# Reordering the end of the recurrence and the start of the nested attention in an eight-sequence transformer kernel

**Trace summary.** How to read it: one execution, slowest core, us unless ns; L and a number is a source line. 1 busy time by engine, 2 the same in 40 slices (tenths; PEclk the granted TensorE clock), 3 DMA queues, 4 the chain that set the end, 5 groups by cost and what they waited for, 6 DMA issues and landing times.

```text
span 3173.7 us, 91724 instructions
## 1 busy us (share of the span) xinstructions
PE 2702.7 (85%) x40004; PEld 1455.6 (46%) x40004; DVE 1822.3 (57%) x3461; ACT 1434.8 (45%) x3155; POOL 649.3 (20%) x700
## 2 busy tenths in 40 slices
PE   3478998789887999789997899878998789987898
PEld 1265434653256423664236642365334753356423
DVE  4454765457753676537655376654766457653364
ACT  1234464445544364343733447344464445544262
POOL 0130221312212121212113122131211312212210
PEclk8699998999899998999989999899988999899998
DMA  3310222112220123201232022311222012220121
GB/s 100 67 23 30 63 78 56 16 52 45 82 51 14 51 50 79 51 13 50 52 88 47 5 71 52 96 23 50 44 78 57 16 51 48 79 48 14 51 44 44
DMA packets 247711, 161.03 MB, mean 51 GB/s; under 512 B 190728, under 2 KB 223752, under 8 KB 241168
## 3 DMA queue, kind: packets, MB, share of 16 engines
q1 hardware_dynamic: 229648, 135.24, 17.2%
q10 hardware_dynamic: 17664, 19.93, 2.6%
HBM read 107.85 MB, written 47.50 MB: 49 GB/s over the span
## 4 chain that ended last, share of the span: by engine, by line
PE 66%; DVE 17%; DMA 6%; issue 5%; ACT 3%; SPq 2%; ACTq 1%; DVEq 0%; POOL 0%
PE bank L991 6%; PE bank L584 5%; PE bank L692 5%; PE bank L1064 4%; PE bank L920 4%; PE bank L711 3%; PE bank L911 3%; PE bank L912 3%; PE bank L979 3%; PE bank L648 3%; DVE mq L1840 2%; PE bank L707 2%; PE bank L678 2%; PE bank L1078 2%; PE bank L750 2%
## 5 line engine op out<-in xcount | busy, mean ns | idle before, releaser
L1328 ACT ACTIVATE arenaB<-bank,arenaB 128x512 f32<-128x512 f32 x512 | 346.9, 685 | 90.3 <-DVE arenaB L1768 84.1
L1768 DVE TENSOR_REDUCE arenaB<-bank 128x2 f32<-128x1024 f32 x256 | 311.4, 1222 | 104.5 <-PE bank L979 104.5
L1537 DVE TENSOR_TENSOR arenaB<-bank,W 128x256 f32<-128x256 f32 x384 | 159.9, 423 | 330.0 <-PE bank L692 323.8
L692 PE MATMUL bank<-arenaB 64*64 64x64 f32 x6144 | 243.7, 231 | 65.5 <-DVE arenaA L1581 51.2
L1482 DVE SCALAR_TENSOR_TENSOR arenaA<-bank,W,arenaA 128x511 f32<-128x511 f32 (+2 forms) x384 | 286.5, 748 | 22.1 <-ACT arenaA L1160 4.0
L991 PE MATMUL bank<-arenaB 128*1 128x512 f32 x1024 | 273.7, 628 | 26.4 <-DVE arenaB L1773 26.4
L1954 POOL TENSOR_TENSOR arenaB<-arenaB,arenaA 128x512 f32<-128x512 f32 x120 | 152.0, 1272 | 617.0 <-DMA arenaA<-comb_scratch 375.1
L711 PE MATMUL bank<-arenaB 64*64 64x64 f32 x6144 | 245.7, 231 | 32.8 <-issue 16.8
L1173 ACT ACTIVATE arenaB<-bank 128x256 f32<-128x256 f32 x384 | 146.9, 385 | 270.1 <-PE bank L711 222.2
L584 PE MATMUL bank<-W 128*128 128x512 f32 x532 | 266.3, 641 | 0.0
L692 PEld LDWEIGHTS bank<-arenaB 64*64 64x64 f32 x6144 | 216.8, 144 | 90.1 <-DVE arenaA L1581 59.0
(11 more groups left out here) (248 smaller groups left out, 5089.6 us busy)
## 6 DMA issues: line engine op xcount, KB each, us to landing
arenaA<-comb_scratch SPq DMA_DIRECT2D x24, 1280.0 KB, 9.1
l_scratch<-arenaB SPq DMA_DIRECT2D x32, 512.0 KB, 2.6
arenaB<-gamma_scratch SPq DMA_DIRECT2D x16, 640.0 KB, 7.9
arenaB<-eg_scratch SPq DMA_DIRECT2D x32, 256.0 KB, 9.3
A<-l_scratch SPq DMA_DIRECT2D x512, 4.0 KB, 1.7
arenaB<-x_scratch SPq DMA_DIRECT2D x512, 4.0 KB
arenaA<-eg_scratch SPq DMA_DIRECT2D x16, 512.0 KB, 7.4
arenaB<-gamma_scratch SPq DMA_DIRECT2D x16, 384.0 KB, 5.6
```

What stands on the lines that cost most here:

```text
L692: mm = pe.matmul(cell(bank, res_half(e, g), q), L[c][s, q, :], T[s, q, :], start=True, stop=True)
L1328: ex = sc.activation(Ering[i % 8], ps[PAIR_BANK[p % 3] + t][:, :], ACT.Exp, bias=mcol[:, i % 8:i % 8 + 1], scale=-1.0, accum_out=zcol[:, i ...
L1537: ve.tensor_tensor(Wm[:, 4 * g:4 * g + 4, :], group(bank, g).rearrange("a (q t) -> a q t", q=4), mask, ALU.mult).then_inc(w_ev.sem, 1)
L1768: ve.tensor_reduce(mcol[:, 2 * (p % 4):2 * (p % 4) + 2], both(bank), AX, ALU.min).then_inc(a_m.sem, 1)
```

**Old kernel.**

- time, median of 3 runs: 3172.46 us (3172.38 to 3176.14)
- the profiled execution: 3175.53 us, span 3173.7 us
- TensorE busy: 2702.7 us, 85% of the span
- VectorE busy: 1822.3 us, 57%
- ScalarE busy: 1434.8 us, 45%
- GpSimd busy: 649.3 us, 20%
- chain that ended last, by engine: PE 66%, DVE 17%, DMA 6%, issue 5%, ACT 3%
- DMA: 247711 packets, 161.03 MB; 190728 packets under 512 B

**Task.**

```python
x = x + gated_delta_net(layernorm(x))   # 16 heads of 64, a state of 64x64 per head, gated RMS norm, W_out
x = x + mixture(layernorm(x))           # 15 experts, 3 of them per token, and a shared one
x = x + attention(layernorm(x))         # 16 heads, softmax, only its column sums weigh V
x = x + nested_attention(x)             # tokens in 4 quarters, of which 128, 64, 32, 16 channels are used; 8 heads
```

**Patch.** After the last chunk, VectorE gates the chunk's output before it scales the other chunks, ScalarE takes the RMS root after it has copied the chunk's solution, and the output projection is one run of 8 products of 512 columns, where it was 8 of 448 and 8 of 64. The chunk-end gammas are put in order in DRAM and spread by two transfers of contiguous rows, where there were four of 16-byte pieces. SyncE reads the first Q of the attention ahead of three stores. Four idle products stand behind the third pair of scores. Ahead of the nested minima, the bias products of K and Q replace four idle products, the ten idle products behind the projections go, and the second spreading of the deviation takes their place.

```diff
 # SyncE
+    for e in range(2):
+        for g in range(2):
+            sp.dma_start(gl2_d[e, :, 4 * g:4 * g + 4],
+                         gl_d[tok_half(e, g), :, 4 * g:4 * g + 4]).then_inc(gl_re.sem, 16)
...
-    sp.wait_ge(gl_st.sem, gl_st.at(b, 16))
+    sp.wait_ge(gl_re.sem, gl_re.at(b, 64))
     for e in range(2):
-        for g in range(2):
-            sp.dma_start(glB[rows(e), :, 4 * g:4 * g + 4],
-                         gl_d[tok_half(e, g), :, 4 * g:4 * g + 4].unsqueeze(0).broadcast_to([64, NC, 4])
-                         ).then_inc(gl_in.sem, 16)
+        sp.dma_start(glB[rows(e), :, :].rearrange("a c q -> a (c q)"),
+                     gl2_d[e, :, :].rearrange("c q -> (c q)").unsqueeze(0).broadcast_to([64, NC * 8])
+                     ).then_inc(gl_in.sem, 16)
...
     attn_store(sp, b, 0, 1, 1)
+    attn_reads(sp, b, 0, 0)
     attn_store(sp, b, 1, 1, 0)
     attn_store(sp, b, 1, 0, 0)
-    attn_reads(sp, b, 0, 0)
     attn_store(sp, b, 1, 1, 1)
 # TensorE
+    def spread(k):
+        for t in range(4):
+            mm = pe.matmul(ps[LN_BANK + 1 - k][:, 128 * t:128 * t + 128],
+                           sd[:, k, t:t + 1].broadcast_to([128, 128]), w("ident"), start=True, stop=True)
+        mm.then_inc(ln_pe.sem, 1)
...
-    early = C * (NC - 1)
-    pe.wait_ge(ot_ev.sem, ot_ev.at(b, NC - 1))
-    for k in range(8):
-        pe.matmul(ps[6][:, 0:early], w("wout", 128 * k, 128 * k + 128), oT[:, k, 0:early],
-                  start=(k == 0), stop=(k == 7))
+    pe.wait_ge(ot_ev.sem, ot_ev.at(b, NC - 2))
     turn_heads(NC - 1, 2 + (NC - 1) % 2)
     pe.wait_ge(ot_ev.sem, ot_ev.at(b, NC))
     for k in range(8):
-        mm = pe.matmul(ps[6][:, early:S], w("wout", 128 * k, 128 * k + 128), oT[:, k, early:S],
+        mm = pe.matmul(ps[6][:, :], w("wout", 128 * k, 128 * k + 128), oT[:, k, :],
                        start=(k == 0), stop=(k == 7))
...
     for p in range(NP):
         scores(p)
+        if p == 2:
+            keep_warm(4)
         if p >= 3:
             row_sums(p - 3)
     for p in range(NP - 3, NP):
         row_sums(p)
-    keep_warm(4, 6)
+    for k, name in enumerate(("kw", "qw")):
+        for e in range(NX):
+            m = D >> e
+            pe.matmul(ps[2 + k][:, 128 * e:128 * e + 128], w(name, p1=m),
+                      w("nb", p1=m).broadcast_to([m, 128]), start=(e == 0), stop=False)
...
     mean(b, 3)
+    keep_warm(1)
+    variance(b, 3)
+    keep_warm(1)
+    pe.wait_ge(ln_dve.sem, ln_dve.at(b, 8))
+    spread(0)
     for e in range(NX):
         m = D >> e
-        for k, name in enumerate(("kw", "qw")):
-            pe.matmul(ps[2 + k][:, 128 * e:128 * e + 128], w(name, p1=m),
-                      w("nb", p1=m).broadcast_to([m, 128]), start=(e == 0), stop=False)
         pe.matmul(ps[4][:, 128 * e:128 * e + 128], w("nb", p1=m).broadcast_to([m, 128]),
                   w("vw", p1=m), start=(e == 0), stop=False)
-    variance(b, 3)
-    keep_warm(1)
-    spread_scale(b, 3)
     pe.wait_ge(b_xn.sem, b_xn.at(b, 1))
...
-    keep_warm(10)
+    spread(1)
 # ScalarE, last chunk
-    else:
+    if c > 0:
+        residual_out(n)
+    y_outs(n)
+    if not nxt:
         sc.wait_ge(var_ok.sem, var_ok.at(n - 1, 1))
         sc.activation(rstd[:, 0:NC - 1, :], var[:, 0:NC - 1, :], ACT.Sqrt, bias=w("rmseps"),
                       scale=1.0 / 64).then_inc(n_sd.sem, 1)
-    if c > 0:
-        residual_out(n)
-    y_outs(n)
 # VectorE, last chunk
-    else:
-        rms(0, 0, NC - 1)
+    elif follow:
+        first_centre(b + 1)
     gated(n, c)
+    if not nxt:
+        inverse_rms(0, 0, NC - 1)
+        normed(0, 1)
...
     variances(n, c)
+normed(1, 2)
+if follow:
+    first_inverse(b + 1)
+normed(2, NC - 1)
+inverse_rms(1, NC - 1, NC)
+normed(NC - 1, NC)
 if follow:
     first_scale(b + 1)
-rms(1, NC - 1, NC)
```

More of the change, by code:

```diff
@@ L261, in build @@
         gl_d = nc.dram_tensor("gl_scratch", [2, NC, 8], F32, kind="Internal").ap()
+        gl2_d = nc.dram_tensor("gl_by_half", [2, NC, 8], F32, kind="Internal").ap()
         cb_d = nc.dram_tensor("comb_scratch", [E, S], F32, kind="Internal").ap()
@@ L292, in build @@
         gm_re = Signal("gamma_reordered", 64)
-        gl_in, eg_in, gm_in = Signal("gl_spread", 64), Signal("eg_spread", 32), [Signal(f"gamma_spread{i}", 32) for i in range(2)]
+        gl_re = Signal("gl_reordered", 64)
+        gl_in, eg_in, gm_in = Signal("gl_spread", 32), Signal("eg_spread", 32), [Signal(f"gamma_spread{i}", 32) for i in range(2)]
         eg_in0 = [Signal(f"eg_first_spread{k}", 32) for k in range(2)]
@@ L424, in gate_stores @@
                                      gmx_d[tok_half(e, g), :, 4 * g:4 * g + 4, :]).then_inc(gm_re.sem, 16)
+                sp.wait_ge(gl_st.sem, gl_st.at(b, 16))
+                for e in range(2):
+                    for g in range(2):
+                        sp.dma_start(gl2_d[e, :, 4 * g:4 * g + 4],
+                                     gl_d[tok_half(e, g), :, 4 * g:4 * g + 4]).then_inc(gl_re.sem, 16)
                 sp.wait_ge(eg_st.sem, eg_st.at(b, 16))
@@ L1126, in layer_norm, with first_squares, first_deviation @@
                 deviation(b, i)
-            def first_norm(b):
+            def first_squares(b):
                 sc.wait_ge(l0_dve.sem, l0_dve.at(b, 1))
                 sc.activation(sq[:, :], xc[:, :], ACT.Square).then_inc(l0_act.sem, 1)
+            def first_deviation(b):
                 sc.wait_ge(l0_pe.sem, l0_pe.at(b, 2))
@@ L1205, in _ @@
             sc.wait_ge(setup.sem, SETUP)
-            first_norm(0)
+            first_squares(0)
+            first_deviation(0)
             gate_exps(0)
@@ L1255, in _ @@
                                       scale=1.0 / 64).then_inc(n_sd.sem, 1)
-                    if c > 0:
-                        residual_out(n)
-                    y_outs(n)
                     if not nxt and follow:
-                        first_norm(b + 1)
+                        first_squares(b + 1)
                     if nxt:
@@ L1266, in _ @@
                     squares_out(n, c)
+                    if not nxt and follow:
+                        first_deviation(b + 1)
                     if nxt:
@@ L1283, in _ @@
                     heads_turned(c)
-                    if c == 2:
+                    if c == 1:
                         sc.wait_ge(var_ok.sem, var_ok.at(n0 + NC - 1, 1))
@@ L1378, in first_centre, with first_inverse, first_scale @@
                 ve.tensor_tensor(xc[:, :], x0[:, :], ps[0][:, :], ALU.subtract).then_inc(l0_dve.sem, 1)
-            def first_scale(b):
+            def first_inverse(b):
                 ve.wait_ge(l0_act.sem, l0_act.at(b, 2))
                 ve.reciprocal(sd[:, 0:1, :], sd[:, 0:1, :]).then_inc(l0_dve.sem, 1)
+            def first_scale(b):
                 ve.wait_ge(l0_pe.sem, l0_pe.at(b, 3))
@@ L1540, in _ @@
             first_centre(0)
+            first_inverse(0)
             first_scale(0)
@@ L1583, in gated, with inverse_rms @@
                                             sz[c % 2].rearrange("a (g t) -> a g t", g=2), ALU.mult, ALU.mult).then_inc(o_dve.sem, 1)
-                def rms(i, c0, c1):
+                def inverse_rms(i, c0, c1):
                     ve.wait_ge(n_sd.sem, n_sd.at(b, i + 1))
@@ L1589, in rms, with normed @@
                     ve.wait_ge(n_rs.sem, n_rs.at(b, i + 1))
-                    if i == 0 and follow:
-                        first_centre(b + 1)
+                def normed(c0, c1):
                     for c in range(c0, c1):
@@ L1930, in _ @@
                 po.wait_ge(gm_in[0].sem, gm_in[0].at(b, 32))
-                po.wait_ge(gl_in.sem, gl_in.at(b, 64))
+                po.wait_ge(gl_in.sem, gl_in.at(b, 32))
                 po.sem_inc(kg_ok.sem, 1)
```

**After the run.** New time over old: 0.9871, so faster.

The changed kernel took 3134.82 us in the median (3130.2 to 3136.38), the kernel before 3173.49 us beside it: a ratio of 0.9871, 95% interval 0.9857 to 0.9885, or 38.7 us less. Run again later it took 3138.72 us against 3177.18 us, a ratio of 0.9873 (0.9853 to 0.9893).

What follows compares the result with a forecast made beforehand. TensorE was taken to bound the recurrence's end, and idle products then SyncE's small reads the nested minima. Savings of 1 to 1.5 and 3.3 us a sequence gave 8 x 4.6 = 37 us off 3172: 3135 us, between 3112 and 3158.

Steps and rivals of the forecast that it cites:

- the recurrence's end: End of each sequence's recurrence, where TensorE sets the time: one 512-column projection run, 1 to 1.5 us saved a sequence.
- the start of the nested attention: Ahead of the nested minima: bias products and second spreading moved, ten idle products gone; 3.3 us saved a sequence.
- the scores: Attention scores: the added idle products, taken together with the reordered gammas, come out even within a microsecond.
- One output projection: Recurrence's end: one 7.2 us run, turn and copy of about 0.8 us ahead, ending at 1434.5 instead of 1435.92.
- The scores and the transfers: Idle products in the scores and reordered gammas (fewer packets, a further round trip before row sums): even within a microsecond.
- Ahead of the nested minima: Moves save 1.5 and about 0.5 us; without ten idle products minima start 2 to 3 us earlier, 1.3 us counting.
- The other side: Nested products: TensorE stays at 1.2 GHz; a quarter at half clock loses 48 us, giving 3183 us; slower 0.06.

**Why the time was as predicted, and its terms were not.**

The prediction was 3135 us, the time 3134.82 us. The sum was right by luck: it was put together from a term that was too small (the recurrence's end), one that was too large (the start of the nested attention) and one that was put at nothing (the scores), and their errors cancelled.

**Cause.** The 38.7 us come from three stages, each of which became shorter in both profiles of the changed kernel: the end of the recurrence by 14.5 and 19.4 us over the eight sequences, the scores by 13.7 and 15.1 us, the nested stage by 19.6 and 7.2 us; 2.5 and 6.1 us were lost elsewhere. Two of the three were shown by undoing them. With the recurrence's end put back alone that stage took 200.9 us, where the six profiles with the new end have 177.6 to 183.8 us. With the four idle products taken out alone the scores took 553.0 us, and with the old transfers put back alone 550.9 us, where the five profiles with both have 536.0 to 544.8 us. The third is less certain: five profiles with the same nested code took 618.8 to 640.0 us for it, the kernel before 643.0. The times of the whole kernel, with one part undone, do not part the causes, as their intervals overlap that of the changed kernel.

**One output projection: right, sized too low.** The prediction took 7.2 us for the single run of 512 columns (it took 7.13), with the last turn and copy ahead of it, and 1 to 1.5 us saved a sequence. It was 1.8 and 2.4 us. From the start of the products to the sum it took 7.17 us in every sequence, before 9.44, so 2.27 us were saved there. What was too large was the price of having the turn, the copy and the gating ahead: the products started 15.6 and 15.0 us behind the last gate in the mean, before 15.2, so 0.5 us later in one profile and 0.15 us earlier in the other, where the turn and copy alone had been put at 0.8 us.

**The scores and the transfers: wrong.** The prediction took both as even within a microsecond. It saw the further round trip in DRAM, but not what the idle products avert nor what the small pieces hold up. Before, in the third sequence, TensorE is busy 2.81 of 5 us during the first minima, its granted clock falls to 0.64, and VectorE waits 0.51, 1.47, 1.47 and 0.74 us for four pairs. With the idle products it stays at 1.00 and VectorE waits 1.47 us once. Without them the clock fell again, to 0.57 in the second sequence, and the stage was 12 to 14 us longer. The Trainium skill, in "TensorE: Matmul & The Clock Gate", section "HAM oscillation — how this bites in real kernels", tells of stretches of work that start at half clock each time, because TensorE had waited between them. The trace agrees: 0.64 behind the waits, 1.00 where they are filled.

The transfers looked even because the wait for the first row sums was 1.26 and 0.86 us in two sequences, and 0.20 us in a third. But in the changed kernel VectorE is at the first weighing 39.1 us behind V's copy, where before it came after 39.5 to 40.9 us in the five sequences in which it did not wait, so the row sums have to be earlier as well. With the gammas in 16-byte pieces these took 9.5 us to land in the third sequence and the store of the row sums behind them 8.6 us, VectorE waited up to 2.97 us, and slower pairs followed; with contiguous rows it was 2.4 and 3.2 us. Neither half gives the gain alone: in the profiles with either undone, 10 to 14 us of the stage's gain were gone. The Trainium skill, in "DMA: Bandwidth & Descriptors", section "Why small descriptors are slow (HBM only)", names a fixed overhead in each packet; the trace agrees in kind, with 15106 packets fewer and the store behind them 5.4 us shorter.

**Ahead of the nested minima: right where TensorE's clock held, wrong where it fell.** The prediction counted 2 us for moving the bias products and the second spreading, and 1.3 us for what the removal of ten idle products could still bring before SyncE's 16 small reads hold the maxima back, 3.3 us in all. The hold is there: in the third sequence the maxima were ready at 1223.41 and left at 1225.62. In the nine sequences of the two profiles in which the granted clock was 1.00 over the 6.5 us behind the attention's residual sum, the stage became 1.9 to 4.6 us shorter, 3.5 us in the mean; the variance was done 4.5 us behind that sum, where it took 6.0 us or more. In the other seven, with a clock of 0.50 to 0.74 there, the stage came out between 3.4 us shorter and 2.4 us longer, 0.7 us longer in the mean. So the sum was 2.45 us a sequence in one profile and 0.9 in the other.

The step that failed is a term that the prediction put at nothing: the loss of the four idle products behind the row sums, which the bias products replaced. They had kept the clock up until the norm. With them and the old order put back, and the ten idle products still out, the clock in the last 6 us of the scores was 1.00 in all eight sequences; in the changed kernel it was so in two and in four of eight. In a bad sequence the product with Wo took 1.72 us and the norm's mean behind it 2.08, each instead of 1.12 us, and the variance was no earlier than before. With the old order the time was 3140.44 us, a ratio of 0.9841 (0.9783 to 0.9900), so the new order brought nothing that can be measured. And the ten idle products, put back alone, moved the minima by 3.8 us and the end of the stage by 0.2 us in the fourth sequence, and the end by 0.1 to 1.3 us in the second to the sixth.

**The other side.** The way to a slower kernel was that TensorE would stay at 1.2 GHz into the nested products. It did so, but for the first of them only: the first products with V took 1.98 us instead of 1.08, and from 1239 us on the clock was 1.00. It cost nothing that can be seen: from the leaving of the first maxima to the second row of maxima the eight sequences took 100.8 us in all, and 101.1 us in the kernel before. The clock cost time ahead of the norm instead, which the prediction did not look at.

**Left open.** How much of the nested stage's gain is the order's and how much the removal's: from 643.0 us the removal alone reaches 630.0 and the new order alone 634.5, both together 618.8 to 640.0, so executions of one code lie further apart than the two. Why the clock falls ahead of the norm in some sequences and not in others with the same code. Which part of the recurrence's end (the single run, the gating ahead of the scaling, the later root) gives what, as they were undone together; and the earlier read of Q, which was not undone alone. That SyncE's reads are what holds the maxima is read from the trace; moving them was not tried.

**What to carry to other kernels.**

An idle product is worth what it averts behind it, and costs only where something waits for its engine: four of them a sequence saved a dozen us over eight sequences where TensorE would have paused, and ten cost 0.1 to 1.3 us in five sequences in which a DMA queue held the result back anyway. So look, at each stage, at the granted clock of the stretch behind and at who ends the next wait. When a stage gets quicker, check what it now arrives at too early; here the quicker scores needed the quicker transfers.

**What the runs showed of the hardware that was not expected.**

- Half clock cost next to nothing where another engine set the pace: with TensorE at a granted clock of 0.50, 19 products for the minima took 10.95 us with VectorE busy throughout, and the way from the first of them to the maxima was 11.46 us in the mean, where it had been 11.26 us at 0.70 to 0.82.
- 16-byte pieces delayed a store that was issued after them on the same queue: the pieces took 9.5 us to land instead of 2.4, and the store took 8.6 us instead of 3.2.
- One and the same kernel lost the clock ahead of the nested norm in some sequences and kept it in others: in one execution three sequences needed 81.5 to 84.0 us for the nested stage, where the other five needed 76.2 to 77.9. Spans of 3128.4 and 3138.0 us differ mostly by that stage (623.4 and 635.8 us).
